# Edge ranking of a graph network kernel: the one-hots of both sides move from VectorE to GpSimd

**Profiler page.** The page is one execution under the profiler, slowest core; times in us unless marked ns, Lnnn a source line. Parts: engine busy times, 40 slices in busy tenths (PEclk is TensorE's granted clock), DMA queues, the critical chain, the costliest instruction groups (busy, mean ns, idle before and its releaser), DMA issues.

```text
span 1752.5 us, 26011 instructions
## 1 busy us (share of the span) xinstructions
PE 1626.5 (93%) x6887; PEld 898.3 (51%) x6887; DVE 1676.4 (96%) x5738; ACT 1498.5 (86%) x3187; POOL 995.1 (57%) x1018
## 2 busy tenths in 40 slices
PE   5999998999999999969999999999899999999994
PEld 3555555444444444435555555555587654545542
DVE  7999999999999999979999999999989999999984
ACT  4777776999999999968888999899999988999982
POOL 0012111788777777757727764774777777533324
PEclk8999999999999999999999999999989999999997
DMA  6111210111112211285444553544455332211100
GB/s 151 49 49 49 61 43 31 58 48 49 50 61 62 62 61 50 69 221 148 136 110 126 149 139 89 148 139 118 125 141 134 100 97 71 55 42 39 47 17 24
DMA packets 161496, 149.72 MB, mean 85 GB/s; under 512 B 64065, under 2 KB 118668, under 8 KB 161222
## 3 DMA queue, kind: packets, MB, share of 16 engines
q1 hardware_dynamic: 130822, 105.15, 20.6%
q0 software_dynamic: 28944, 42.25, 9.4%
q10 hardware_dynamic: 1584, 0.66, 0.1%
HBM read 92.11 MB, written 56.31 MB: 85 GB/s over the span
## 4 chain that ended last, share of the span: by engine, by line
DVE 49%; POOL 23%; issue 11%; PE 7%; ACT 5%; DMA 3%; SPq 2%; POOLq 0%; DVEq 0%; ACTq 0%
DVE EL L1262 7%; DVE EL L1265 7%; POOL G L713 6%; POOL sorted_rows L682 6%; POOL masks L698 5%; DVE EL L1255 5%; POOL row_buf L708 4%; DVE X L1144 4%; DVE X L1134 3%; PE bank L979 3%; DVE stats L1134 3%; DVE bank L1262 2%; DVE mv L1139 2%; ACT EL L799 2%; DVE S L1233 2%
## 5 line engine op out<-in xcount | busy, mean ns | idle before, releaser
L979 PE MATMUL bank<-EL,wT 128*128 128x512 f32 x1476 | 782.3, 629 | 36.4 <-DVE EL L1265 24.5
L799 ACT ACTIVATE EL<-EL 128x512 f32<-128x512 f32 x984 | 599.9, 631 | 34.9 <-DVE EL L1255 28.1
L792 ACT ACTIVATE EL<-bank 128x512 f32<-128x512 f32 x492 | 290.6, 594 | 89.6 <-PE bank L979 75.8
L979 PEld LDWEIGHTS bank<-EL,wT 128*128 128x128 f32 x1476 | 237.1, 190 | 242.9 <-issue 134.2
L713 POOL DMA_INDIRECT G<-totals,meta x300 | 302.0, 1007 | 98.0 <-issue 90.5
L790 ACT ACTIVATE EL<-bank,cols 128x512 f32<-128x512 f32 x492 | 328.8, 684 | 32.5 <-PE bank L979 22.6
L1265 DVE SCALAR_TENSOR_TENSOR EL<-EL,bank 128x512 f32<-128x512 f32 x492 | 326.7, 671 | 16.2 <-ACT EL L799 15.3
L1262 DVE SCALAR_TENSOR_TENSOR EL<-bank,cols,EL 128x512 f32<-128x512 f32 x369 | 268.5, 736 | 6.2 <-ACT EL L799 5.7
L723 POOL TENSOR_SCALAR S<-S,mv,rs 128x128 f32<-128x128 f32 x100 | 86.6, 875 | 251.0 <-ACT rs L826 250.7
L1255 DVE TENSOR_SCALAR EL<-EL 128x512 f32<-128x512 f32 x492 | 206.1, 434 | 4.8 <-ACT EL L790 4.2
L966 PE MATMUL bank<-gate_diag,S 128*128 128x128 f32 x984 | 205.7, 291 | 0.0
(11 more groups left out here) (176 smaller groups left out, 2598.9 us busy)
## 6 DMA issues: line engine op xcount, KB each, us to landing
X<-in_x SPq DMA_DIRECT2D x98, 256.0 KB, 2.8
out<-S SPq DMA_DIRECT2D x98, 256.0 KB, 2.4
totals<-G SPq DMA_DIRECT2D x75, 256.0 KB
G<-sorted_src SPq DMA_DIRECT2D x1, 6400.0 KB, 20.8
row_buf<-sorted_src SPq DMA_DIRECT2D x25, 256.0 KB, 3.4
X<-totals SPq DMA_DIRECT2D x25, 256.0 KB, 2.9
row_buf<-in_src SPq DMA_DIRECT2D x24, 256.0 KB, 3.3
G<-totals,meta POOLq DMA_INDIRECT x300
```

Of the source, the lines that this page charges most:

```text
L792: act.activation(EL[c], bank[:, site_bank(arg, k), :], ACT.Exp).then_inc(act_done[c], 1)
L799: act.activation(EL[c], EL[c], ACT.Ln, bias=1.0).then_inc(act_done[c], 1)
L979: pe.matmul(bank[:, to, :], wT[:, w_at, :], EL[c], start=False, stop=True, skip_group_check=True).then_inc(pe_done[c], 1)
```

**Old kernel.**

- median of 3 runs: 1753.09 us (1749.31 to 1757.89)
- profiled execution, its time: 1754.28 us
- profiled execution, span: 1752.5 us
- PE busy: 1626.5 us (93%)
- DVE (VectorE) busy: 1676.4 us (96%)
- ACT (ScalarE) busy: 1498.5 us (86%)
- POOL (GpSimd) busy: 995.1 us (57%)
- chain that ended last: DVE 49%, POOL 23%, issue 11%, PE 7%, ACT 5%, DMA 3%

**Reference program.**

```python
def spmm(x):
    msgs = edge_val[:, None] * x[edge_col]
    return jax.ops.segment_sum(msgs, edge_row, num_segments=n)
...
for _ in range(3):
    cur = spmm(cur)
    acc = acc + cur
x = _layernorm(x + acc)          # edge_row = src, edge_col = dst, edge_val = edge_weight
...
x = sp(atomic_embedding)         # sp: softplus
g = f_ij @ Wg.T
u = sp(x @ Wi.T + bi)
msg = sp(x[idx_j] @ Wj.T + bj) * g
u = u + jax.ops.segment_sum(msg, idx_i, num_segments=x.shape[0])
for k in range(3):
    h = sp(sp(u) @ res_W1[k].T + res_b1[k])
    u = u + h @ res_W2[k].T + res_b2[k]
u = sp(u)
return gate * x + u @ Wv.T + bv
# and at the end: x = _layernorm(x + that)
```

**Modification.** The comparisons that make the one-hots are issued by GpSimd and not by VectorE. The shift by 8 bits that gave the upper digit of the row side is gone: the comparison reads byte 1 of each 32-bit node number, at a stride of four bytes. VectorE's "rank" waits for the one-hots, which it had made itself before, and the broadcast of the node numbers waits for the comparisons of the group before last. The planner gets durations for the new tasks and two other lags (5.2 for 8.0, 1.3 for 1.6).

```diff
+        upper_digit = row_buf[:].bitcast(mybir.dt.uint8).rearrange("p (e b) -> p e b", b=4)[:, :, 1]
...
-        hi_row = [carve(GW, I32) for _ in range(2)]
...
-  "hot one": (0.39, 0.47), "hot rows": (1.21, 1.29),
+  "hot one": (0.39, 0.47), "hot one pool": (1.3, 1.5), "hot rows": (0.81, 0.89), "hot rows pool": (1.8, 2.0),
...
-        PAYLOAD_DUE, PAYLOAD_LAG, WIDE_DUE, WIDE_LAG = 13, 4.0, 10, 8.0
-        RANK_DUE, RANK_LAG, MSG_DUE, MSG_LAG = 10, 1.6, 805, 9.2
+        PAYLOAD_DUE, PAYLOAD_LAG, WIDE_DUE, WIDE_LAG = 13, 4.0, 10, 5.2
+        RANK_DUE, RANK_LAG, MSG_DUE, MSG_LAG = 10, 1.3, 805, 9.2
...
                 elif op == "rows wide":
                     if arg > 1:
-                        sp.wait_ge(hi_split, arg - 1)
+                        sp.wait_ge(onehotT_ready, arg - 1)
...
+            def tile_onehots_of(t):
+                g, j = t // TPG, t % TPG
+                pool.tensor_scalar(oh_hi[g % 2][j], digits, e_cols[:, 1, t:t + 1], None, ALU.is_equal)
+                return pool.tensor_scalar(oh_lo[g % 2][j], digits, e_cols[:, 2, t:t + 1], None, ALU.is_equal)
...
+                elif op == "row hot":
+                    g = arg
+                    if g == 0:
+                        pool.wait_ge(iotas, 6)
+                    pool.wait_ge(row_bcast[g % 2], 16 * (g // 2 + 1))
+                    if g > 1:
+                        pool.wait_ge(place_psum, (g - 1) * TPG)
+                    for c in range(2):
+                        last = pool.tensor_scalar(oh_hiT[g % 2][c], upper_digit[:, four(g)], hi_no[:, c:c + 1], None, ALU.is_equal)
+                    last.then_inc(onehotT_ready, 1)
+                elif op == "tile hot":
+                    if arg == 0:
+                        pool.wait_ge(iotas, 6)
+                        pool.wait_ge(idx_ready, 1)
+                    if arg >= 2 * TPG:
+                        pool.wait_ge(cum_added, arg - 2 * TPG + 2)
+                        pool.wait_ge(place_read, arg - 2 * TPG + 1)
+                    tile_onehots_of(arg).then_inc(tile_onehots, 1)
...
-                elif op == "row hot":
-                    g = arg
-                    dve.wait_ge(row_bcast[g % 2], 16 * (g // 2 + 1))
-                    if g > 1:
-                        dve.wait_ge(place_psum, (g - 1) * TPG)
-                    dve.tensor_scalar(hi_row[g % 2], src_rows[:, four(g)], 8, None, ALU.logical_shift_right).then_inc(hi_split, 1)
-                    dve.wait_ge(hi_split, g + 1)
-                    for c in range(2):
-                        last = dve.tensor_scalar(oh_hiT[g % 2][c], hi_row[g % 2], hi_no[:, c:c + 1], None, ALU.is_equal)
-                    last.then_inc(onehotT_ready, 1)
-                elif op == "tile hot":
-                    if arg >= 2 * TPG:
-                        dve.wait_ge(cum_added, arg - 2 * TPG + 2)
-                        dve.wait_ge(place_read, arg - 2 * TPG + 1)
-                    tile_onehots_of(arg).then_inc(tile_onehots, 1)
                 elif op == "rank":
                     g, j = arg // TPG, arg % TPG
+                    if j == 0:
+                        dve.wait_ge(onehotT_ready, g + 1)
                     if g:
                         dve.wait_ge(places_added, g)
+                    dve.wait_ge(tile_onehots, arg + 1)
```

More of the change, by code:

```diff
@@ L195, in gnn_kernel @@
         offs_read = sem("offs_read")
-        link_sem, hi_split, places_added = sem("link"), sem("hi_split"), sem("places_added")
+        link_sem, places_added = sem("link"), sem("places_added")
         srcT_ready, wg_zeroed = sem("srcT_ready"), sem("wg_zeroed")
@@ L262, in gnn_kernel @@
                 "lin bias": (1.375, 1.58), "y": (2.30, 2.53), "products": (0.89, 1.12), "products bias": (1.40, 1.63), "hot four": (1.57, 1.65),
-                "count": (0.88, 1.2), "scan": (2.2, 2.3), "offsets": (0.5, 0.7), "table": (3.5, 3.6), "hot one": (0.39, 0.47), "hot rows": (1.21, 1.29),
+                "count": (0.88, 1.2), "scan": (2.2, 2.3), "offsets": (0.5, 0.7), "table": (3.5, 3.6), "hot one": (0.39, 0.47), "hot one pool": (1.3, 1.5), "hot rows": (0.81, 0.89), "hot rows pool": (1.8, 2.0),
                 "cum": (0.22, 0.5), "place": (0.86, 1.03), "rank": (0.62, 0.70), "pos": (0.08, 0.16), "near": (2.4, 2.5), "copy four": (1.01, 1.13),
@@ L371, in rank_tasks @@
             for g in range(EG):
-                task("dve", "row hot", g, "hot rows", RANK_DUE + g * TPG * RANK_LAG, ("sp", "rows wide", g), ("pe", "place", (g - 1) * TPG - 1) if g > 1 else None, ("dve", "row hot", g - 1) if g else None)
+                task("pool", "row hot", g, "hot rows pool", RANK_DUE + g * TPG * RANK_LAG, ("sp", "rows wide", g), ("pe", "place", (g - 1) * TPG - 1) if g > 1 else None, ("pool", "row hot", g - 1) if g else None)
                 for j in range(TPG):
                     t = g * TPG + j
-                    task("dve", "tile hot", t, "hot one", RANK_DUE + t * RANK_LAG, ("pe", "cum", t - 2 * TPG) if t >= 2 * TPG else None,
-                         ("dve", "rank", t - 2 * TPG) if t >= 2 * TPG else None, ("dve", "tile hot", t - 1) if t else ("dve", "columns out", None))
+                    task("pool", "tile hot", t, "hot one pool", RANK_DUE + t * RANK_LAG, ("pe", "cum", t - 2 * TPG) if t >= 2 * TPG else None,
+                         ("dve", "rank", t - 2 * TPG) if t >= 2 * TPG else None, ("pool", "tile hot", t - 1) if t else ("dve", "columns out", None))
                     task("act", "cum copy", t, "copy", RANK_DUE + t * RANK_LAG, ("pe", "cum", t - 1) if t else None, ("pe", "place", t - 2) if t > 1 else None)
-                    task("pe", "cum", t, "cum", RANK_DUE + t * RANK_LAG, ("act", "cum copy", t), ("dve", "tile hot", t))
-                    task("pe", "place", t, "place", RANK_DUE + t * RANK_LAG, ("dve", "row hot", g), ("pe", "cum", t), ("pe", "place", t - 1) if t else None, takes=("place", t))
-                    task("dve", "rank", t, "rank", RANK_DUE + t * RANK_LAG, ("pe", "place", t), ("dve", "tile hot", t), ("dve", "pos", g - 1) if g else None,
+                    task("pe", "cum", t, "cum", RANK_DUE + t * RANK_LAG, ("act", "cum copy", t), ("pool", "tile hot", t))
+                    task("pe", "place", t, "place", RANK_DUE + t * RANK_LAG, ("pool", "row hot", g), ("pe", "cum", t), ("pe", "place", t - 1) if t else None, takes=("place", t))
+                    task("dve", "rank", t, "rank", RANK_DUE + t * RANK_LAG, ("pe", "place", t), ("pool", "tile hot", t), ("dve", "pos", g - 1) if g else None,
                          ("dve", "rank", t - 1) if t else None, frees=("place", t))
@@ L442, in gnn_kernel @@
         for g in range(EG):
-            task("sp", "rows wide", g, "rows wide", WIDE_DUE + g * WIDE_LAG, ("dve", "row hot", g - 2) if g > 1 else None, ("sp", "rows wide", g - 1) if g else None)
+            task("sp", "rows wide", g, "rows wide", WIDE_DUE + g * WIDE_LAG, ("pool", "row hot", g - 2) if g > 1 else None, ("sp", "rows wide", g - 1) if g else None)
             task("sp", "payload in", g, "payload in", PAYLOAD_DUE + g * PAYLOAD_LAG)
@@ L1163, in near @@
                 link(dve.tensor_scalar(fix_idx[0:ET, :], near_f[0:ET, 0:1], -1.0, None, ALU.add))
[L1165 to L1168, removed]
             for _, op, arg in lineup["dve"]:
```

**Forecast.** VectorE was taken to bound the ranking, but the end to move with GpSimd's gathers: 215 + 83 + 127 from about 30, plus 17, gives 472 for 484, 12 us rounded to 10: 1743 us, 8 in 10 between 1695 and 1800.

**After the run.** Change in run time: +3.3%.

The changed kernel took 1812.25 us (median of four runs, 1804.88 to 1818.06), the kernel before 1753.52 beside it: ratio 1.0329, 95% interval 1.0304 to 1.0354. The spans of the profiled executions are 1810.9 and 1752.5 us, 58.4 us apart.

What follows compares the result with a forecast made beforehand.

Steps and rivals of the forecast that it cites:

- VectorE bounds the ranking, and 93 us leave it: Edge ranking: VectorE is busy 39.86 of 40 us; the change takes comparisons and a shift of about 93 us from it.
- A comparison on GpSimd costs 0.8 us for 256 columns and 1.1 for 512: One-hots on GpSimd: durations estimated from its 827 ns normalisations of 128x128, together 215 us of comparisons.
- GpSimd's queue up to the end of the base gathers: GpSimd from about 30 us: comparisons 215, normalisations 83, gathers 127, table wait 17; ends at 472 where it is 484.
- The end moves only as far as the gathers move, plus at most 14 us: Last stretch, VectorE taken as full: end follows GpSimd's gathers, plus at most the 14 us between 1354 and 1368.
- The way to the other side: Ranking: SBUF slowing, 256-column comparison 1.05 us, ranking and gathers 50 us later, about 1795 us; slower by over 0.5%: 0.32.

**Why the prediction was wrong.**

The prediction was 1743 us, a small gain, within 1695 to 1800; the kernel took 1812.

**What happened.** The one-hots in this form are more work than GpSimd has time for while the edges are ranked, and the order in which the engines work was planned for a GpSimd that is one and a half times faster. VectorE, TensorE and ScalarE stood in their fixed queues behind ranking steps whose one-hots were not there, and loads of node rows stood in SyncE's queue behind broadcasts that waited for GpSimd. The first 330 us, first before, then after the change:

```profile
0.00:330.00 330.00, 294.00 (x1215) 171.96 (x1215) 315.62 (x1306) 233.43 (x468) 61.67 (x83) 0.97 0.23 63
```
```profile
0.00:330.00 330.00, 263.61 (x1068) 159.53 (x1068) 235.69 (x908) 200.05 (x388) 301.41 (x306) 0.93 0.20 57
```

VectorE was busy 315.6 us (third number of busy time) before the change and 235.7 us after it: its idle time there rose from 14 to 94 us, more than the 38 us by which its busy time in the whole span fell. Of the 94 us, the profile puts 25.3 to node rows that had not been loaded, 22.7 to the place matmuls of the ranking and 13.9 to one-hots. The share of the late loads in the loss is open: with the measured durations in the planner they cost 2.7 us there, but with the two old lags put back still 26.1, and both kernels are faster than the change. By 330 us ten groups of 512 node rows had got through the dense network and not fourteen. That backlog was never made up, because VectorE and TensorE are nearly full from there to the end. Windows from 330 us on (busy us of PE, PEld, DVE, ACT, POOL), first the kernel before, then the change:

```profile
330.00:1800.00 1470.00, 1332.48 (x5673) 726.33 (x5672) 1360.82 (x4433) 1265.12 (x2720) 933.43 (x936) 0.98 0.31 88
```
```profile
330.00:1800.00 1470.00, 1381.40 (x5819) 754.70 (x5819) 1403.17 (x4556) 1302.08 (x2800) 958.60 (x962) 0.98 0.32 89
```

The change leaves VectorE 42.4 us more to do after 330 us, and its idle time after 330 us grows from 61.7 to 77.7 us: 42.4 + 16.0 = 58.4 us, the difference of the spans. The same account over all kernels that were run, each number from its trace (dense groups: groups of 512 node rows that are nearly through the dense network; all times in us):

| kernel | dense groups by 330 us | VectorE idle to 330 us | VectorE busy after 330 us | first source gather | span |
|---|---|---|---|---|---|
| before | 14 | 14 | 1360.8 | 1354.3 | 1752.5 |
| the change | 10 | 94 | 1403.2 | 1390.1 | 1810.9 |
| measured durations in the planner | 14 | 72 | 1376.7 | 1380.0 | 1776.5 |
| normalisations on VectorE | 13 | 63 | 1385.1 | 1313.3 | 1789.3 |
| both of these | 15 | 32 | 1355.3 | 1312.6 | 1743.0 |
| old lags | 13 | 82 | 1386.6 | 1383.1 | 1787.2 |
| row side alone on GpSimd | 15 | 17 | 1347.2 | 1331.9 | 1748.3 |
| tile side alone on GpSimd | 16 | 26 | 1342.2 | 1323.5 | 1741.0 |

The span goes with VectorE's work after 330 us and not with the first source gather. That 330 us, this work and VectorE's idle time after it add up to the span is so by definition; what the table shows is that the idle time there stays between 58 and 78 us while the work differs by 61. The two kernels whose gathers begin at 1313 us are 46 us apart.

**How much is which cause.** The kernel's planner was told 1.3 us for GpSimd's pair of comparisons of a tile, where 2 x 0.917 were measured, and 1.8 us for the pair of a group, where 2 x 1.558 were. With nothing edited but these two planned durations (to 1.87 and 3.15 us) the kernel took 1776.9 us, 35 us less; with nothing edited but the normalisations of the first 25 node groups, moved from GpSimd to VectorE, 1789.1 us, 23 us less; with both 1749.7 us, 0.3% faster than the kernel before (0.9958 to 0.9990). So the loss came from the planned order and GpSimd's load together, about 35 us from the order; that the other 23 are the load alone is argued and not shown, because the planner orders all queues anew after every edit. How far the time moves by a changed order that is neither better nor worse informed was not measured. Going back to the two old lags alone gave 1786.9 us; that is the order as well, but the lags and the measured durations were not tried together.

The time is not lost by one-hots on GpSimd as such: with the tile side alone there, and GpSimd busy 40.00 us of 40, the kernel took 1742.9 us. Nor is it mainly that the two engines slow each other in SBUF. From 40 to 300 us the cap (the clamp inside softplus, 128x512) took VectorE 418 ns before and 567 ns in the change, but still 528 ns with both edits, where the loss is gone.

Step by step:

- *VectorE bounds the ranking, and 93 us leave it.* The bound was read rightly, and 89 us of instructions went (56.4 + 22.4 + 10.4). But VectorE's busy time fell by only 38 us. In the ranking its normalisation of X took 518 ns for 365, the cap 567 for 418, the first half of a rank 416 for 342; over the span these three grew by 9.8 + 6.9 + 7.2 = 24 us. Most of the rest is in the records: busy time counts a moment once in which two instructions overlap, and is not the sum of the instructions. VectorE's lines add up to 1915.0 us before and 1851.3 after, its busy time is 1676.4 and 1638.9, so the overlap fell from 239 to 212 us.
- *A comparison on GpSimd costs 0.8 us for 256 columns and 1.1 for 512.* Mis-sized: 0.917 and 1.558 us (medians), 269 us in all and not 215. The step took the 827 ns of the 128-column normalisation mostly for fixed cost. From 256 to 512 columns the time rises by 0.64 us, 2.5 ns a column, though the two also differ in type.
- *GpSimd's queue up to the end of the base gathers: 472 us.* They ended at 512. With the measured durations put in for the two estimates the same sum gives 472 + 54 = 526, so it was the terms that made it too early, and the sum itself is 14 us too long. A forecast by that sum, 42 us later than 484, would have been about 1795 us and near the measured time, but for the wrong reason: with the planner put right the last base gather started at 510.3 us, as in the change, and the kernel took 35 us less.
- *The end moves only as far as the gathers move, plus at most 14 us.* This is the step that failed. The source gathers began 36 us later and the end came 58 us later; with the normalisations moved they began 41 us earlier than in the kernel before, and the kernel was 34 us slower. Before the change the first edge group was taken up at 1368.2 us, 14 us after the first source gather. With the row side alone on GpSimd the gathers began 22 us earlier than before the change, and the first edge group was taken up at 1369.1 all the same, so the dense work was hardly behind the gathers to begin with; the prediction took the gathers for the one that leads, and the 14 us for all that the other could give or cost. The dense work was left out of the sum, though VectorE can fall behind with it while it waits for one-hots.
- *The way to the other side: the engines slow each other in SBUF, comparisons take 1.05 us, the ranking ends 50 us later, 1795 us.* The direction was right, and the mechanism was not what cost the time. GpSimd's comparisons took 0.917 us (median), and it was mainly VectorE's instructions that grew, by 24 us. The ranking ended only 17 us later (318.5 for 301.4), and the kernel with the planner put right ended it 29 us later than before and was faster than the change.
- *Not considered:* the diff gives the planner 1.3 and 1.8 us for the pairs, and the prediction's own estimates were 1.6 and 2.2. An order planned for durations that its author does not believe is a cost to be forecast; by the single edits it was the larger of the two causes.

**What to carry to other kernels.**

When work moves to an engine with spare time, measure one such instruction on that engine in the shape that is meant, and put the measured duration wherever an order is planned by it: here that alone was worth 35 of 59 us. Look also at what stands behind a new wait in the queue that issues the transfers. Where two chains end close together, a gap of a few microseconds between them tells nothing of which one leads; ask how much work of each is left at the point where the change stops acting. Moving a part of it (the tile side alone) beat moving all of it, by 69 us.

**What the runs showed of the hardware.**

GpSimd takes 917 ns for a comparison of 128x256 in bf16 with a scalar per partition that VectorE does in 283, and 1558 ns for 128x512 from bytes at a stride of four to f32. The Trainium skill, GPSIMD Engine Reference, section 3.1, gives 769 ns measured for 512 elements as the best case of a tight loop; the 512-column comparison here took twice that, and for it the measurement decides.

VectorE's instructions grow longer beside a busy GpSimd, some forms and others not. Groups by line from 40 to 300 us, first before, then after:

```profile
L1265 DVE SCALAR_TENSOR_TENSOR EL<-EL,bank 128x512 f32<-128x512 f32 x55 | 36.8, 678 | 0.0
L1305 DVE SCALAR_TENSOR_TENSOR masks<-row_buf,masks 128x128 f32<-128x128 int32 x92 | 31.5, 342 | 0.0
...
L1255 DVE TENSOR_SCALAR EL<-EL 128x512 f32<-128x512 f32 x54 | 22.5, 418 | 0.0
L1144 DVE TENSOR_SCALAR X<-X,mv,rs 128x128 f32<-128x128 f32 x56 | 16.4, 365 | 0.0
```
```profile
L1311 DVE SCALAR_TENSOR_TENSOR masks<-row_buf,masks 128x128 f32<-128x128 int32 x87 | 36.2, 416 | 13.6 <-POOL G L750 13.4
...
L1283 DVE SCALAR_TENSOR_TENSOR EL<-EL,bank 128x512 f32<-128x512 f32 x41 | 27.8, 677 | 0.0
L1273 DVE TENSOR_SCALAR EL<-EL 128x512 f32<-128x512 f32 x41 | 23.3, 567 | 8.6 <-ACT EL L813 8.6
...
L1167 DVE TENSOR_SCALAR X<-X,mv,rs 128x128 f32<-128x128 f32 x48 | 19.4, 518 | 0.1
```

The maximum of a tile in SBUF and a bank in PSUM kept its duration (678 and 677 ns); the rank, which reads two tiles in SBUF, and the tensor-scalar forms from SBUF to SBUF grew. They grew unevenly: half of the ranks still took 344 ns or less, as before, but the longest took 834 ns and not 351. The Trainium skill, SBUF — State Buffer, "Who interferes with whom", says that a VectorE instruction with two SBUF inputs contends with a GpSimd instruction that reads SBUF, that tensor-scalar forms can enter a mode that contends as well, and that one with at most one SBUF input outside these modes does not; the trace agrees, by these four pairs of lines.

TensorE's granted clock shows the starving as well. Windows of 4 us around the stall shown in the section on the result:

```profile
148.00:152.00 4.00, 0.67 (x2) 0.61 (x3) 0.64 (x2) 0.00 (x0) 4.00 (x4) 0.82 0.17 66
152.00:156.00 4.00, 4.00 (x10) 2.36 (x9) 2.11 (x6) 1.57 (x3) 4.00 (x6) 0.50 0.19 66
156.00:160.00 4.00, 4.00 (x24) 2.94 (x24) 2.05 (x5) 2.39 (x5) 4.00 (x4) 0.83 0.00 0
160.00:164.00 4.00, 4.00 (x17) 2.24 (x16) 3.97 (x20) 2.18 (x4) 4.00 (x6) 1.00 0.18 66
```

TensorE was busy 0.67 us of the 4 us from 148 on, in which its clock fell from 1.00. From 152 to 156 us it stood at 0.50, the lower of its two levels (1.2 GHz of 2.4), and from 160 us on it was back at 1.00. At the lower level four place matmuls took 2.04 us, for 1.13 us at the full clock in the same trace. From 120 to 160 us the mean was 0.83, and 1.00 in the same window before the change.
